# Carrying the residual without its mean through the last four stages of a fused image network

## The diff under test

From the global attention on, the residual is kept without its mean (`held`, 64 channels and, as a 65th, the row's sum). The norms of pool, qkv and route then take their centred input from it, and have no row sum and no centring of their own. The values' weights lose their mean over the outputs, which goes into a 65th column, so that attention updates both; the pooled rows are centred, and their means go to `totals`, spread by 32 small matmuls before the first mix. The last stage adds the mean back: in the product on VectorE, as a bias on ScalarE. The values' projection now comes in two pieces (7 tiles, 1 tile). The mask transfers carry 8 rows instead of 32, and the windows' scores contract over 104 rows instead of 128. The late loads are issued after the first mask. ORDER is laid anew on every engine.

```diff
-def norm_square(nc, ln, n1, w):
-
-    nc.scalar.wait_ge(ln["centred"], n1)
+def norm_square(nc, ln, ready, count, w):
+
+    nc.scalar.wait_ge(ready, count)
     nc.scalar.activation(w["sq"][:, :, 0:C], w["xc"], ACT.Square, scale=C ** -0.5).then_inc(ln["squared"], 1)
...
             sp.dma_start(net.t[:, 1], d["x"][:, 1]).then_inc(net.x_loaded[1], 16)
+            sp.dma_start(net.idents[:], k["idents"]).then_inc(net.idents_loaded, 16)
+
+        def rest():
             sp.dma_start(wc[:, late], d["weights"][:, late]).then_inc(rest_loaded, 16)
-            sp.dma_start(net.idents[:], k["idents"]).then_inc(net.idents_loaded, 16)
             sp.dma_start(net.t[:, 2], d["x"][:, 2]).then_inc(net.x_loaded[2], 16)
             sp.dma_start(net.t[:, 3], d["x"][:, 3]).then_inc(net.x_loaded[3], 16)
             sp.dma_start(net.w1b[:].rearrange("p a e -> p (a e)"), d["experts1_bias"]).then_inc(wide_loaded, 16)
             sp.dma_start(net.w2b[:], d["experts2_bias"]).then_inc(wide_loaded, 16)
 
-        return {"start": start}
+        return {"start": start, "rest": rest}
 
     def scalar(act):
...
-            nc.vector.tensor_tensor(wc[:, COLS["left"]], wc[:, COLS["left"]], wc[:, NWC:NWC + C],
-                                    ALU.add).then_inc(scaled, 1)
+            nc.vector.tensor_tensor(wc[:, COLS["left"]], wc[:, COLS["left"]], wc[:, NWC:NWC + C], ALU.add)
+            at = COLS["v3"].start
+            columns, total = wc[:, at:at + C], wc[:, at + C:at + C + 1]
+            link(nc.vector.tensor_reduce(total, columns, AX.X, ALU.add))
+            nc.vector.scalar_tensor_tensor(columns, total.to_broadcast([C + 1, C]), -1.0 / C, columns, ALU.mult,
+                                           ALU.add).then_inc(scaled, 1)
...
     LAID = 16 * (2 * 3 + HEADS * 3)
-    MASKED = slice(3 * 2 * HD, 4 * 2 * HD)
+    MASKED = slice(3 * 2 * HD, 3 * 2 * HD + MASK_ROWS)
+    USED = slice(0, MASKED.stop)
...
+        def mask(p):
+            if p == 0:
+                sp.wait_ge(net.vector_set, 2)
+            else:
+                sp.wait_ge(km_zeroed, 1)
+            lay_mask(p)
+
...
-                        ins = nc.tensor.matmul(out, qg[:, p, hq, tok], km[:, p, hq, :, tok], start=False, stop=False,
+                        ins = nc.tensor.matmul(out, qg[USED, p, hq, tok], km[USED, p, hq, :, tok], start=False, stop=False,
                                                skip_group_check=True)
...
-            nc.vector.tensor_tensor(tv[:, i, h], tv[:, i, h], o[h][:], ALU.add).then_inc(added, 1)
+            nc.vector.tensor_tensor(res[n][:, :, 0:C], res[n][:, :, 0:C], o[h][:], ALU.add).then_inc(added, 1)
...
-            n1, w, src = base + j + 1, wk[j], net.t[:, j]
+            n1, w = base + j + 1, wk[j]
             if part == "sum":
                 dve.wait_ge(net.attended, j + 1)
                 set_ones(nc, w)
-                norm_sum(nc, ln, n1, src, w)
-                norm_centre(nc, ln, n1, src, w)
...
         def diagonal(b):
             low = slice(E2, 2 * E2)
             dve.wait_ge(turned, b + 1)
-            nc.vector.tensor_tensor(rows_out[:], ps_x, over(w2b[0:TRIPLE], PAIR), ALU.add).then_inc(rows_ready, 1)
+            rows, total = rows_out[:, :, 0:C], rows_out[:, :, C]
+            totals = net.totals[:, PAIR * b:PAIR * b + PAIR]
+            nc.vector.tensor_tensor(rows, ps_x, over(w2b[0:TRIPLE], PAIR), ALU.add).then_inc(rows_ready, 1)
             dve.wait_ge(rows_ready, ROWED * b + 1)
-            nc.vector.tensor_copy(rows_part[:], rows_out[:]).then_inc(rows_ready, 1)
+            nc.vector.tensor_reduce(total, rows, AX.X, ALU.add).then_inc(rows_ready, 1)
             dve.wait_ge(rows_ready, ROWED * b + 2)
-            nc.vector.tensor_tensor(rows_part[low], rows_out[low], rows_part[low], ALU.subtract).then_inc(rows_ready, 1)
+            nc.vector.scalar_tensor_tensor(rows, spread(total, C), -1.0 / C, rows, ALU.mult, ALU.add).then_inc(rows_ready, 1)
+            nc.vector.tensor_scalar(totals, total, 1.0 / C, None, ALU.mult).then_inc(rows_ready, 1)
+            dve.wait_ge(rows_ready, ROWED * b + 4)
+            nc.vector.tensor_copy(rows_part[:], rows).then_inc(rows_ready, 1)
+            nc.vector.scalar_tensor_tensor(totals[low], total[low], 1.0 / C, totals[low], ALU.mult,
+                                           ALU.subtract).then_inc(rows_ready, 1)
+            dve.wait_ge(rows_ready, ROWED * b + 5)
+            nc.vector.tensor_tensor(rows_part[low], rows[low], rows_part[low], ALU.subtract).then_inc(rows_ready, 1)
 
         def add(j):
             dve.wait_ge(spread_out, j + 1)
-            nc.vector.scalar_tensor_tensor(net.t[:, j], ps_s, 1.0 / LIFT, net.t[:, j], ALU.mult,
-                                           ALU.add).then_inc(added, 1)
+            out = net.res[j][:, :, 0:C]
+            nc.vector.scalar_tensor_tensor(out, ps_s, 1.0 / LIFT, out, ALU.mult, ALU.add).then_inc(added, 1)
+
+        def totals():
+            sums = net.held[:, :, :, C]
+            dve.wait_ge(spread_out, B + 1)
+            nc.vector.scalar_tensor_tensor(sums, ps_t, C / LIFT, sums, ALU.mult, ALU.add).then_inc(added, 1)
+            dve.wait_ge(added, B + 1)
+            nc.vector.tensor_scalar(net.mean[:], sums, 1.0 / C, None, ALU.mult).then_inc(added, 1)
 
         return {**by_part(norm), "weights": weights, "max": largest, "prob": divide, "top": eight, "rest": others, "mask": keep,
...
+        def totals():
+            pe.wait_ge(net.qkv_added, (NT // 2) * B)
+            for j in range(B):
+                for g in range(NT):
+                    ins = nc.tensor.matmul(ps_t[:, j, g:g + 1], mask_parts[:, j, P * g:P * g + P], net.totals[:, j:j + 1],
+                                           start=True, stop=True)
+            ins.then_inc(spread_out, 1)
+
...
+            elif k == PROJ - 1:
+                ins = nc.vector.tensor_scalar(vf[h][:, 0, 0:V], bank[:, 0:V], IWS, None, ALU.mult)
             else:
-                nc.vector.tensor_scalar(vf[h][:, :, 0:C], tiles(bank)[:, SPLIT:NT], IWS, None, ALU.mult)
-                ins = nc.vector.scalar_tensor_tensor(vl[h][:, 0:SPLIT, 0:C], tiles(bank)[:, 0:SPLIT], IWS,
-                                                     vh[h][:, 0:SPLIT, 0:C], ALU.mult, ALU.subtract)
+                ins = nc.vector.scalar_tensor_tensor(vl[h][:, 0:SPLIT, 0:V], tiles(bank[:, 0:V * SPLIT], SPLIT), IWS,
+                                                     vh[h][:, 0:SPLIT, 0:V], ALU.mult, ALU.subtract)
             ins.then_inc(proj_low, 1)
...
-                ins = nc.vector.scalar_tensor_tensor(net.t[:, n, 2 * p + k], outs[:, k, 0:C], rinv[:, k:k + 1],
-                                                     net.t[:, n, 2 * p + k], ALU.mult, ALU.add)
+                tile = res[n][:, 2 * p + k, 0:V]
+                ins = nc.vector.scalar_tensor_tensor(tile, outs[:, k, 0:V], rinv[:, k:k + 1], tile, ALU.mult, ALU.add)
             ins.then_inc(added, 1)
...
                 pe.wait_ge(proj_low, piece_count(n, PROJ, k - 1))
-            if n == 1 and k == PROJ - 1:
+            elif k == PROJ - 1:
+                pe.wait_ge(proj_low, 1)
...
-                last = natural_bank(nc, net, proj_bank(n, k), xT, "v3")
+                c = slice(COLS["v3"].start, COLS["v3"].start + V)
+                for g in range(SPLIT) if k < HIGHS else (SPLIT,):
+                    out, x = proj_bank(n, k)[:, V * (g % SPLIT):V * (g % SPLIT) + V], xT[:, g * P:(g + 1) * P]
+                    nc.tensor.matmul(out, x, net.wa[:, c], start=True, stop=False, skip_group_check=True)
+                    last = nc.tensor.matmul(out, x, net.wb[:, c], start=False, stop=True, skip_group_check=True)
             last.then_inc(proj, 1)
...
             n, w = image(q, h, i), wk[h]
-            if step == 0:
-                dve.wait_ge(net.qkv_added, (NT // 2) * (n + 1))
-                norm_sum(nc, ln, base + n + 1, tq[:, i, q, h], w)
-                if past(n, 0, 2 * NT):
-                    dve.wait_ge(ln["normed"], base + n - 1)
-                norm_centre(nc, ln, base + n + 1, tq[:, i, q, h], w)
...
-                nc.vector.tensor_tensor(mixed_v[:, g // 2 % 2],
-                                        ps_e[:, g % BANKS].rearrange("p (c e) -> p c e", e=E3),
-                                        over(gates[q][h][:, g], C), ALU.mult).then_inc(weighted, 1)
+                if n == 0 and g == 0:
+                    dve.wait_ge(net.pool_added, B + 1)
+                nc.vector.scalar_tensor_tensor(mixed_v[:, g // 2 % 2],
+                                               ps_e[:, g % BANKS].rearrange("p (c e) -> p c e", e=E3),
+                                               res[n][:, g, C:C + 1], over(gates[q][h][:, g], C), ALU.add,
+                                               ALU.mult).then_inc(weighted, 1)
...
+                if n == 0 and g == 1:
+                    act.wait_ge(net.pool_added, B + 2)
                 for e in range(E3):
```

(85 more changed lines are left out.)

538 lines of the change are left out of this document (267 added, 271 removed).

## The program it belongs to

```python
x = window_attention_block(x)        # shifted 8x8 windows, mask between regions, 4 heads, then an MLP
x = gated_pair_block(x)              # left * sum(right) * gate, out projection, LayerNorm(out + pair)
t = x as (images, 1024 tokens, 64 channels)
t = t + softmax(n n^T) n                       with n = LN(t)   # global attention ("attend")
t = t + scatter(expert FFN of the top 8 tokens of 32 experts)(LN(t))   # "pool"
t = t + softmax(q k^T / TEMP) v                with q, k, v from LN(t)  # third attention ("qkv")
t = t + sum over the top 2 of 8 experts of p_e * (LN(t) W_e + b_e)     # "route"
# LN here: (v - mean) / sqrt(var + 1e-5), without scale and bias
```

## Baseline

| | before |
|---|---|
| median of 3 runs | 408.07 us (404.73 to 427.15) |
| profiled execution, its own time | 404.24 us |
| its span, slowest core | 402.4 us (cores 399.7 to 402.4) |
| TensorE busy | 304.2 us (76%), 4264 matmuls |
| VectorE busy | 316.8 us (79%), 584 instructions |
| ScalarE busy | 283.9 us (71%), 479 instructions |
| GpSimd busy | 245.6 us (61%), 189 instructions |
| mask transfers | 8 of 64 KB, 8.5 us from issue to landing |

### One profiled run, no edit

One profiled execution on the slowest core, in us unless ns is written; L12 is line 12 of the kernel. 1 busy time (PEld: TensorE's weight loads), 2 busy tenths in 40 slices (PEclk: granted clock), 3 DMA queues, 4 the chain that ended last, 5 costly groups with the idle time before them and its releaser, 6 DMA issues.

```text
span 402.4 us, 10342 instructions; the slowest of 8 cores (399.7 to 402.4 us)
## 1 busy us (share of the span) xinstructions
PE 304.2 (76%) x4264; PEld 215.8 (54%) x4264; DVE 316.8 (79%) x584; ACT 283.9 (71%) x479; POOL 245.6 (61%) x189
## 2 busy tenths in 40 slices
PE   0147978787775567999999946589987999996671
PEld 1123645464554334677865942258974887882310
DVE  5178967879778276857859996899799798878997
ACT  1235659989685585988789814466876788986995
POOL 6282264162877859576682334034489798996894
PEclk9999999999996799999999975879999899999986
DMA  7912222311001200201010000001000000000011
GB/s 173 182 44 75 62 81 54 90 45 54 2 2 55 78 2 2 78 3 28 2 28 2 23 21 0 20 8 42 3 2 15 2 9 10 2 4 0 2 53 52
DMA packets 8649, 14.16 MB, mean 35 GB/s; under 512 B 2516, under 2 KB 3865, under 8 KB 8602
## 3 DMA queue, kind: packets, MB, share of 16 engines
q1 hardware_dynamic: 6572, 8.74, 8.7%
q10 hardware_dynamic: 2030, 4.76, 4.4%
HBM read 7.33 MB, written 1.05 MB: 21 GB/s over the span
## 4 chain that ended last, share of the span: by engine, by line
PE 48%; DVE 20%; ACT 13%; POOL 8%; issue 4%; DMA 4%; ACTq 1%; DVEq 0%
PE banks L1154 5%; DMA staged<-in_experts_dram 4%; PE banks L1824 3%; PE banks L1826 3%; PE banks L1140 3%; PE banks L1141 3%; PE banks L1797 3%; POOL work_hl L124 2%; PE banks L138 2%; PE banks L822 2%; DVE f_mixed_v L1999 2%; PE banks L841 2%; DVE a_nmax L1660 2%; DVE work_ss L97 2%; DVE bl_gll L571 2%
## 5 line engine op out<-in xcount | busy, mean ns | idle before, releaser
L103 POOL TENSOR_TENSOR work_rstd<-work_ss,nhalf 128x8 f32<-128x8 f32 x28 | 50.5, 1805 | 57.3 <-DVE work_ss L97 57.2
L1732 POOL TENSOR_TENSOR a_prl<-a_pr,a_prh 128x896 f16<-128x896 f32 x32 | 61.8, 1945 | 33.0 <-ACT a_prh L1712 32.8
L1707 ACT ACTIVATE a_pr<-banks 128x1024 f32<-128x1024 f32 x32 | 32.2, 1021 | 15.5 <-PE banks L1826 15.4
L1660 DVE TENSOR_REDUCE a_nmax<-banks 128x1 f16<-128x1024 f32 x32 | 39.2, 1224 | 4.9 <-PE banks L1797 4.1
L1084 ACT ACTIVATE a_ex<-banks,shift 128x1024 f32<-128x1024 f32 x32 | 34.5, 1109 | 5.0 <-PE banks L1141 4.6
L124 POOL TENSOR_TENSOR work_hl<-work_xn,work_hl 128x504 f16<-128x504 f32 (+1 forms) x18 | 22.2, 1234 | 22.6 <-ACT work_hl L116 22.6
L1824 PE MATMUL banks<-a_qx,a_kh 128*128 128x128 f16 x256 | 32.8, 225 | 0.0
L1826 PE MATMUL banks<-a_qm,a_kl 128*128 128x128 f16 x256 | 32.7, 224 | 0.0
L2052 ACT ACTIVATE f_mixed_s<-banks,f_gates 128x64 f32<-128x64 f32 x128 | 27.1, 509 | 5.3 <-PE banks L366 5.3
L1712 ACT ACTIVATE a_prh<-a_pr 128x896 f16<-128x896 f32 x32 | 30.1, 951 | 0.6
L91 ACT ACTIVATE work_sq<-work_xc 128x512 f32<-128x512 f32 x28 | 17.7, 630 | 17.6 <-DVE work_xc L84 17.6
(11 more groups left out here) (265 smaller groups left out, 1131.4 us busy)
## 6 DMA issues: line engine op xcount, KB each, us to landing
staged<-in_experts_dram ACTq DMA_DIRECT2D x8, 256.0 KB, 4.1
staged<-in_experts_dram ACTq DMA_DIRECT2D x4, 512.0 KB, 4.0
tokens<-in_x_dram SPq DMA_DIRECT2D x4, 256.0 KB, 9.0
bl_km<-qk_high SPq DMA_DIRECT2D x32, 32.0 KB, 2.0
a_xTb<-work_xT SPq DMA_DIRECT2D x8, 128.0 KB, 2.3
out_dram<-tokens SPq DMA_DIRECT2D x4, 256.0 KB, 2.2
bl_qg<-qk_high SPq DMA_DIRECT2D x12, 64.0 KB, 2.0
bl_km<-const_mask_rows_dram SPq DMA_DIRECT2D x8, 64.0 KB, 8.5
```

The source lines that it names most:

```text
L103: nc.gpsimd.tensor_tensor(w["rstd"], w["ss"], nhalf, ALU.pow).then_inc(ln["rstd"], 1)
L1660: nc.vector.tensor_reduce(nmax[:, g, C:C + 1], ps_a, AX.X, ALU.max, negate=True).then_inc(maxed, 1)
L1707: nc.scalar.activation(pr[:, g % RING], ps_s[:, g % 2], ACT.Exp).then_inc(exped, 1)
L1732: nc.gpsimd.tensor_tensor(prl[:, r], pr[:, r, 0:P * SPLIT], prh[:, r], ALU.subtract).then_inc(low, 1)
```

## Expected

It took nearly full VectorE and TensorE from the global attention on, and transfers in the first 20 us, as limits. 2.7 + 3 + 1.5 - 2.5 - 0.5 = 4.2 us off 404.7 gave 400.5, rounded to 400; range 391 to 408 us.

## On the chip

Change in run time: -0.93%.

| | before | after |
|---|---|---|
| median, all executions | 407.77 us (20 runs, 403.26 to 427.15) | 402.58 us (20 runs, 400.28 to 405.85) |
| ratio | | 0.9907, 95% interval 0.9878 to 0.9937 |
| profiled execution, its own time | 404.24 us | 400.28 us |
| its span, slowest core | 402.4 us | 398.5 us (cores 395.1 to 398.5) |
| TensorE / VectorE busy | 304.2 / 316.8 us | 309.2 / 305.2 us |

The kernel is 0.9% faster. The ratio leaves disturbed executions out and so is nearer to 1 than the two medians are.

A forecast was written before the change was run, and what follows sets the result against it.

The forecast's parts named there:

- the base: Whole kernel: the 4.2 us saving was taken off the lowest measured time, 404.7 us, giving 400.5 us, rounded to 400.
- the order of the steps: Every engine: the new order of steps was counted as zero, with the widest error.
- Two pairs leave the chain before the pooling's end: Between attention and expert pooling: two row sums with their centrings leave the chain, about 2.7 us less.
- The other ten pairs: Remaining row sums and centrings, mostly beside full TensorE work: of their 15 us, 3 us counted as saved.
- Mask transfers: Load at the start: masks shrink from 512 to 128 KB, some 2.2 us, of which 1.5 us counted as saved.
- Scores over 104 rows: Windows' attention: they stream as many columns as before, so they save nothing.
- The totals' wait: Before the first mix: 32 small matmuls after the third attention's last addition, with two small VectorE steps, add 2.5 us.
- Splitting the projection and centring the rows: Values' projection and pooled rows: splitting the one and centring the other cost perhaps 0.5 us.
- The slower side: Last stage: TensorE idles and the clock falls, 6 to 8 us lost against 5 gained, 412 us; slower by over 2%: 0.08.

## Looking back

### Why the prediction was wrong: a sum near the measured change, from terms that were not, set against the wrong level

The prediction was 400.0 us with a range of 391 to 408; the measured 402.58 us lies in it, and faster was the right direction. Its change was too large by the level it started from: the sum took 4.2 us off the lowest of three times, 404.7 us, and the result was set against their median, 408.07 us, so that it forecast 2.0% where the ratio is 0.9907, 0.9%. Of this the failed step is the base: "From the lowest measured time of 404.7 us". The sum's 4.2 us itself is close to the measured change, 0.93% of 407.77 us or 3.8 us, but that is luck: its mechanism, steps that leave the path, is not what the runs showed, and the order of the steps, which it counted as zero, decides even the sign.

The main cause of the measured gain is the order of the steps behind about 148 us, together with the code that has 12 row sums and 12 centrings less. The code alone does not gain; the new order with the old code in it was tried only with the steps put back by hand, and lost. With the new code in the old order the kernel took 411.06 us, 0.8% more than before (ratio 1.0084). With the new order in the second half only, the new code took 407.13 us (0.9978), with it in the first half only 408.89 us (1.0064), with both 402.58 us (0.9907). With the pairs put back by hand into the new order it took 424.61 us. Two stretches show it: from the last addition of the global attention to the first maximum of the third 24.8 us before, 24.4 with the new code in the old order, 19.5 after; the 32 maxima 94.8, 96.3 and 92.2 us. Of the 5.3 us in the first of these, 2.6 only moved ahead of that addition, to which the kernel takes 71.3 us for 68.7 from the gated block's last one. The mean clock in the first stretch was 0.66, 0.72 and 0.74 (core 0); what that is worth there no run shows.

Point by point:

- "The order of the steps I count as zero, with the widest error": wrong, and the step that hid the mechanism. It is worth 1.1 to 1.6% in the second half of the kernel alone, more than the whole change.
- Two pairs leave the chain before the pooling's end, 2.7 us: VectorE did lose 2.85 us there, but in the old order only 0.4 us of time went. The chain moved to GpSimd's power of 1.64 us and cut of 1.12 us, beside which VectorE had worked. The larger gain there, 5.3 us, came only where the experts' rows were laid ahead of the last addition, and 2.6 us of it were paid for before that addition.
- The other ten pairs, 3 us beside a full TensorE: the sign depends on the order. The 32 maxima took 1.5 us more in the old order and 2.6 us less in the new. In 92 us of the third attention TensorE was busy for 84.0 us before and, with the new code in the old order, for 83.9 us with VectorE at 75.6 us in place of 82.9: it waited for single steps of VectorE, not for its sum.
- Mask transfers, 1.5 us at the start: nothing. With 32 rows again the kernel took 402.47 us against 402.58. These bytes are not what the first steps wait for: in the kernel before, ScalarE (core 0) sat idle for 8.3 us until expert weights had landed at 16.0 us, and cut the weights that the first projection needs only from 17.0 us on; in the changed kernel it cuts them from 11.7 us on.
- Scores over 104 rows save nothing: right, 251 ns a matmul against 243. The Trainium skill, page "TensorE: Matmul & The Clock Gate", section "Why this matters for your kernels", has the same rule, that a matmul over few rows takes the time of one over all 128; this trace agrees.
- The totals' wait, 2.5 us: it is there, and smaller. From the last addition to the first mix the kernel needs 2.2 us for 1.4. Its 32 matmuls take 0.95 us, not the 1.98 us of the gather's 32, from which they were priced. What the sum left out is the mean added in the product on VectorE: 748 ns for 686, 1.0 us over its 16 instructions; in the old order the mixes took 32.2 us for 31.2, in the new one 31.0.
- Splitting the projection and centring the rows, 0.5 us: too little in the old order (TensorE's waits for the two pieces come to 1.4 us and three times 0.6 us), but in the new order the wait of the second piece is 0.2 us.
- The slower side, new order and totals leaving TensorE idle at the end with a lower clock, 412 us: did not happen. The mixes take 31.0 us for 31.2. Nor does its sum give 412: 6 to 8 us lost against 5 gained leave 405.7 to 407.7 us from the base of 404.7 us, and 409 to 411 us from the median.

What the prediction did not see is the start. ScalarE's early steps are laid so that the projection weights no longer wait behind expert weights, and the first exponential of the windows' attention comes at 31.0 us for 38.7. All 7.7 us are gone by its last exponential (112.5 and 111.8 us). A part of where they went is visible: core 0 of the changed kernel runs at half clock, 1.2 GHz, from 45 to 55 us, behind a stretch in which TensorE was busy for 3.35 of 5 us:

```profile
40.00:45.00 5.00, 3.35 (x42) 2.09 (x42) 3.22 (x12) 1.01 (x3) 0.00 (x0) 1.00 0.35 93
45.00:50.00 5.00, 2.77 (x35) 2.31 (x36) 3.04 (x3) 2.70 (x4) 3.30 (x2) 0.50 0.19 46
50.00:55.00 5.00, 5.00 (x44) 2.79 (x43) 2.27 (x6) 3.07 (x7) 1.58 (x2) 0.50 0.49 116
```

The kernel before keeps the full clock, 2.4 GHz, there on core 0, and keeps it also behind the 5 us from 50 us, in which TensorE was busy for 2.73. Eight window scores take 0.57 us in the chain at the lower level and 0.35 us at the full one. On core 7 the mean clock from 40 to 80 us was 0.96, on the other seven 0.79 to 0.87, and its windows' attention ended at 106.3 us, the others' at 110.7 to 114.1. From first to last exponential core 7 took 76.3 us, the other seven 80.7 to 82.6, and the cores of the kernel before 73.2 in the median. So the clock goes with 4 to 6 of the 7.5 to 9.4 us by which this stretch grew; no run changed the clock alone, and this stays a comparison of cores. Nor does a core that keeps its clock there keep the lead: core 7 was 6.1 us ahead of the median core at 164.7 us, lost 3.7 of them in the global attention, where its clock was at half from 217 to 227 us, and ended 1.4 us ahead at the last mix. The Trainium skill, page "TensorE: Matmul & The Clock Gate", section "Part 1: The HAM clock gate", says that the array's clock is throttled to half unless it is kept busy. The two levels in this trace agree; that low activity brought the fall does not come out of it at 217 us, where the profile has core 7's TensorE busy for 9.8 of the 10 us before.

Whether the 7.7 us are worth anything is open. An edit that put one of the waits back and moved the start by 2.6 us took 404.24 us, 1.7 us more, with overlapping intervals. With the early half in its old order only three cores lost the clock between 30 and 70 us, but six, these three among them, lost it in the global attention; the slowest core sets the time, and the kernel took 407.13 us, while the two cores that met neither were as quick as any of the changed kernel's. Why the clock falls on some cores and not on others that run the same steps is open.

### What to carry to other kernels

Removing work from the busiest engine of a kernel whose engines are laid in a fixed order can give nothing until the order is laid again: here what was removed turned into waits for the next engine in the chain. So price such a change per stretch by what stands in the chain once the work is out, and time the new code in the old order, and each half of the new order, before crediting either. The Trainium skill, page "Perfetto Trace Analysis", section "Identifying the Most-Contended Engine", says to take the engine with the highest occupancy first; here that was VectorE at 79%, and the code with 12 row sums and 12 centrings less, which took 11.6 us off its busy time, made the kernel 0.8% slower until the order followed, which is the case for that page's next section, to look for what ends the gaps within a regime.

When forecasting, start from the middle of the measured times, not from the lowest: here the difference of 3.3 us was nearly as large as the effect.

When a kernel on 8 cores scatters, look at its cores one by one: a loss that only some of them take still sets the time.

### What the runs showed of the hardware

- The granted clock differs from core to core: in one execution of one kernel, cores 2, 4 and 5 had 0.81 to 0.85 in stretches between 40 and 80 us in which cores 3, 6 and 7 had 1.00, and they ended the stage 3.6 to 6.1 us behind them.
- It can fall while TensorE counts as busy: on core 7 of the changed kernel TensorE was busy for all of each 5 us from 210 to 225 us, and the clock was 1.00, 0.71 and 0.50. Among its matmuls from 210 to 220 us were 32 of the experts' gather and 64 of four columns. The stretch around it took 75.0 us for 71.3 on the seven other cores.
- 32 matmuls of one column behind 32 weight loads of 128 columns took 0.95 us, 30 ns each, less than half of what 32 matmuls of the gather took (32 columns each, float32, 1.99 us).
- An addition of a third operand to the mix's product on VectorE is not free: the instruction went from 686 ns (L1999) to 748 ns (L2051) in the mean, over 16 of them 1.0 us.
- In the global attention all 8 cores ran at the full granted clock, 1.00 from 185 to 205 us, with TensorE busy for 19.3 to 19.7 of the 20 us.
